# Time warping from both ends: forward and backward halves on separate partition halves, products with column groups in turn

### What does this kernel compute?

```python
D = jnp.sqrt(jnp.maximum(aa + bb - 2.0 * ab, 0.0))          # 64 x 256 distances
R[i, j] = D[i, j] + min(R[i-1, j], R[i, j-1], R[i-1, j-1])   # cost table, row by row
path = backtrack(R)                                          # diagonal, then up, then left
expanded[j] += small[i]    for every (i, j) on the path
x = x + tanh(gate) * expanded
```

### What was edited?

The 8 forward halves now lie on partitions 0 to 63 and the 8 reversed ones on 64 to 127 (the host lays out the context accordingly). TensorE reads tokens forward only, and takes the four column groups in turn inside each of the four accumulation steps. ACT turns the reversed half of the squared distances while it clamps them (two half-height Relus per row of the table in place of one), copies the reversed halves' last row turned onto partitions 0 to 63 for the join (a shuffle on DVE before), and turns the reversed halves' masks ahead of the second set of products. Those now put the two halves of a sequence into different banks, 8 banks in all, so DVE makes eight additions to `x` in place of four.

```diff
             pe.wait_ge(sem("dt_ctx"), 1)
-            for k in range(KR):
-                for q in range(4):
-                    if k == 0:
-                        pe.wait_ge(sem("ln_done"), 4 * NC + q + 1)
-                    for e in range(4):
-                        ins = nc.tensor.matmul(ps[q * 32:(q + 1) * 32, k, 0:S], ctx_pairs[:, e, q, k, :],
-                                               tokens_of_seq(xn, 2 * q + e // 2, e % 2), start=(e == 0), stop=(e == 3))
+            def compared(out, stationary, tokens, ready, count):
+
+                for e in range(4):
+                    for quad in range(4):
+                        b = quad % 2 * 4 + e
+                        if ready is not None and e % 2 == 0 and quad < 2:
+                            pe.wait_ge(sem(ready), count + b // 2 + 1)
+                        ins = nc.tensor.matmul(ps[quad * 32:(quad + 1) * 32, out, 0:S], stationary(quad, e), tokens[:, b * S:(b + 1) * S],
+                                               start=(e == 0), stop=(e == 3))
                 ins.then_inc(sem("dt_products"), 1)
...
+            compared(0, lambda quad, e: ctx_pairs[:, e, quad, 0, :], xn, "ln_done", 4 * NC)
+            compared(4, lambda quad, e: C("sequences")[:, e * 32:(e + 1) * 32], sc1, "dt_squares", 0)
+            for k in range(1, KR):
+                compared(k, lambda quad, e: ctx_pairs[:, e, quad, k, :], xn, None, 0)
...
                 pe.wait_ge(sem("dt_on"), KR - k)
+                pe.wait_ge(*need("dt_turned", KR - k))
                 for e in range(4):
-                    for q in range(4):
-                        rows = slice(q * 32, (q + 1) * 32)
-                        on = ta[rows, k, :] if e % 2 == 0 else backwards(ta[rows, k, :])
-                        ins = nc.tensor.matmul(bank(q)[:, e // 2 * S:(e // 2 + 1) * S], ctok[rows, e, k * P:(k + 1) * P], on,
-                                               start=(k == KR - 1 and e == 0), stop=(k == 0), skip_group_check=True)
-                        if k == 0 and e == 3:
+                    for quad in range(4):
+                        h, b = quad // 2, quad % 2 * 4 + e
+                        rows = slice(quad * 32, (quad + 1) * 32)
+                        ins = nc.tensor.matmul(bank(4 * h + b // 2)[:, b % 2 * S:(b % 2 + 1) * S], ctok[rows, e, k * P:(k + 1) * P],
+                                               (ta if h == 0 else turned_on)[rows, k, :], start=(k == KR - 1 and b % 2 == 0),
+                                               stop=(k == 0), skip_group_check=True)
+                        if k == 0 and b % 2 == 1:
                             ins.then_inc(sem("dt_y"), 1)
...
             def rooted(k):
                 act.wait_ge(sem("dt_dist2"), k + 1)
-                nc.scalar.activation(part(dist2, k, DW), part(dist2, k, DW), ACT.Relu).then_inc(sem("dt_clamped"), 1)
+                low, high = part(dist2, k, DW), part(summed, k, DW)
+                nc.scalar.activation(low[0:64, :], high[0:64, :], ACT.Relu)
+                nc.scalar.activation(low[64:128, :], backwards(high[64:128, :]), ACT.Relu).then_inc(sem("dt_clamped"), 1)
...
             straighten(act, 1)
+            act.wait_ge(sem("dt_row"), KR * WAVES)
+            nc.scalar.activation(other[0:64, :], backwards(table[64:128, KR, last:last + S]), ACT.Copy).then_inc(sem("dt_other"), 1)
...
             spread_next(act, 1)
+            for k in range(KR - 1, -1, -1):
+                act.wait_ge(sem("dt_on"), KR - k)
+                nc.scalar.activation(turned_on[64:128, k, :], backwards(ta[64:128, k, :]), ACT.Copy).then_inc(sem("dt_turned"), 1)
...
-            step(nc.vector.stream_shuffle(other, own_row, OTHER_HALF))
             step(nc.vector.tensor_tensor(meet, shifted_row, own_row, ALU.min))
-            step(nc.vector.tensor_tensor(meet, meet, backwards(other), ALU.add))
+            dve.wait_ge(*need("dt_other", 1))
+            step(nc.vector.tensor_tensor(meet, meet, other[upper, :], ALU.add))
...
-            for c in range(NC):
-                dve.wait_ge(sem("dt_y"), c + 1)
-                nc.vector.scalar_tensor_tensor(part(x, c), bank(c), tg[:, 1:2], part(x, c), ALU.mult, ALU.add).then_inc(sem("x_dt"), 1)
+            def add(c, h, count):
+                dve.wait_ge(sem("dt_y"), count)
+                return nc.vector.scalar_tensor_tensor(part(x, c), bank(4 * h + c), tg[:, 1:2], part(x, c), ALU.mult, ALU.add)
+
+            add(0, 0, 1)
+            step(add(2, 0, 2))
+            add(0, 1, 3).then_inc(sem("x_dt"), 1)
+            step(add(1, 0, 5))
+            add(1, 1, 7).then_inc(sem("x_dt"), 1)
+            add(2, 1, 7).then_inc(sem("x_dt"), 1)
+            step(add(3, 0, 7))
+            add(3, 1, 8).then_inc(sem("x_dt"), 1)
```

More of the change, by code:

```diff
@@ L123, in shape_constants @@
     put("sequences", np.broadcast_to(f[None, :] // 32 == f[None, :] % 32 // 8, (P, P)))
-    put("joined", (f[:, None] % 16 == 7) & (x[None, :] % 32 == f[:, None] // 16 * 4 + 2 * (x[None, :] // 32)))
+    put("joined", (f[:, None] % 8 == 7) & (f[:, None] < 64) & (x[None, :] % 32 == 2 * (f[:, None] // 8 + 8 * (x[None, :] // 32))))
     put("origin", np.where(f[:, None] % 8 == 0, 0.0, BIG))
@@ L137 @@
 BLOCK_ABOVE = [i // 8 * 8 + (i + 7) % 8 for i in range(32)]
-OTHER_HALF = [(i + 8) % 32 for i in range(32)]
 ACOLS, ATOT = column_map([("wq", HP * P), ("wk", HP * P), ("wv", HP * P), ("wo", HP * P),
@@ L180, in build @@
             "lo_lnk": ("dt_handed", S // 64 + 6), "lo_pts": ("dt_lrow", 8), "lo_qbd1": ("dt_log", 4), "lo_sqk": ("dt_dist", 4),
-            "dt_clamped": ("gates", 1), "dt_joined": ("mo_gu", NC * (EPAIR + 1)), "dt_start": ("dt_cleared", 1), "ctok_in": ("loaded", 16 * 5),
+            "dt_clamped": ("gates", 1), "dt_joined": ("mo_gu", NC * (EPAIR + 1)), "dt_start": ("dt_cleared", 1), "dt_other": ("small_zeroed", 5), "dt_turned": ("x_a0", NC + 1), "ctok_in": ("loaded", 16 * 5),
             "lo_tables": ("dt_squares", NC), "lo_x": ("dt_dist2", 4), "lo_o2s": ("dt_in3", 16 * 4),
-            "lo_sqq": ("dt_in0", 16), "lo_sub": ("dt_nx0", 16), "lo_xs": ("dt_in1", 16 * 1), "lf_y": ("dt_y", NC), "lf_shifted": ("dt_products", 5),
+            "lo_sqq": ("dt_in0", 16), "lo_sub": ("dt_nx0", 16), "lo_xs": ("dt_in1", 16 * 1), "lf_y": ("dt_y", 2 * NC), "lf_shifted": ("dt_products", 5),
         }
@@ L853, in build @@
         ctx_pairs = big[:, ctx_at:ctx_at + 4 * 4 * KR * 32].rearrange("p (e q k x) -> p e q k x", e=4, q=4, k=KR)
-        TOK_AT = 8192
+        TOK_AT, SUM_AT = 8192, 4096
         ctok = big[:, TOK_AT:TOK_AT + 4 * KR * P].rearrange("p (e f) -> p e f", e=4)
-        assert (KR + 1) * RW <= TOK_AT and ctx_at + 4 * 4 * KR * 32 <= BIG_COLS
+        assert (KR + 1) * RW <= SUM_AT and ctx_at + 4 * 4 * KR * 32 <= BIG_COLS
         def path_tile(v, at):
@@ L876, in build @@
         iota = C("iota")
-        join_at = y[:, 1024:2048]
+        last = 1 + (NBLK - 1) * CW
+        other = y[:, 1024:1024 + S]
+        meet, diag, eq = (y[0:64, 1024 + i * S:1024 + (i + 1) * S] for i in range(1, 4))
+        summed = big[:, SUM_AT:SUM_AT + KR * S]
+        turned_on = path_tile(big, SUM_AT)
         DCH = KR
@@ L881, in build @@
         NEXT_GROUPS = (7, 8), (6, 7), (4, 6), (1, 4)
[L883 to L889, removed]
         def backwards(v):
@@ L896, in dtw_pe @@
             pe.wait_ge(sem("dt_ctx"), 1)
-            for k in range(KR):
-                for q in range(4):
-                    if k == 0:
-                        pe.wait_ge(sem("ln_done"), 4 * NC + q + 1)
-                    for e in range(4):
-                        ins = nc.tensor.matmul(ps[q * 32:(q + 1) * 32, k, 0:S], ctx_pairs[:, e, q, k, :],
-                                               tokens_of_seq(xn, 2 * q + e // 2, e % 2), start=(e == 0), stop=(e == 3))
-                ins.then_inc(sem("dt_products"), 1)
-                if k == 0:
-                    for q in range(4):
[L907 to L911, removed]
+            def compared(out, stationary, tokens, ready, count):
[6 more added lines that the diff above has]
+                                               start=(e == 0), stop=(e == 3))
+                ins.then_inc(sem("dt_products"), 1)
+            compared(0, lambda quad, e: ctx_pairs[:, e, quad, 0, :], xn, "ln_done", 4 * NC)
+            compared(4, lambda quad, e: C("sequences")[:, e * 32:(e + 1) * 32], sc1, "dt_squares", 0)
+            for k in range(1, KR):
+                compared(k, lambda quad, e: ctx_pairs[:, e, quad, k, :], xn, None, 0)
             pe.wait_ge(*need("dt_joined", 1))
             for h in range(2):
-                ins = nc.tensor.matmul(bank(5)[0:AWAY, 0:1], C("joined")[:, h * AWAY:(h + 1) * AWAY], ends[:, h:h + 1],
+                ins = nc.tensor.matmul(bank(5)[0:AWAY, 0:1], C("joined")[0:64, h * AWAY:(h + 1) * AWAY], ends[0:64, h:h + 1],
                                        start=(h == 0), stop=(h == 1))
@@ L990, in squared @@
                 dve.wait_ge(sem("dt_products"), k + 2)
```

(36 more changed lines are left out.)

### What does the profiler show before the change?

The page is one execution under the profiler, slowest core; times in us unless marked ns, Lnnn a source line. Parts: engine busy times, 40 slices in busy tenths (PEclk is TensorE's granted clock), DMA queues, the critical chain, the costliest instruction groups (busy, mean ns, idle before and its releaser), DMA issues.

```text
span 865.8 us, 13364 instructions; the slowest of 8 cores (861.5 to 865.8 us)
## 1 busy us (share of the span) xinstructions
PE 647.0 (75%) x4845; PEld 401.1 (46%) x4846; DVE 596.5 (69%) x1266; ACT 476.0 (55%) x820; POOL 279.9 (32%) x243
## 2 busy tenths in 40 slices
PE   4798898959990008326878764579999999999995
PEld 1455343534350005105445321247777777777774
DVE  1677364864237894988557449468888888888883
ACT  3467636601251013572679456157777877777774
POOL 0455000471120000000366204155555555555550
PEclk9789999979995558655979967589999999999998
DMA  7185000000101100000000030031141414140110
GB/s 196 65 285 205 1 0 0 1 0 1 40 10 28 27 3 1 0 0 1 1 1 2 1 122 0 7 135 35 48 146 30 147 33 160 32 160 22 31 34 22
DMA packets 13280, 43.99 MB, mean 51 GB/s; under 512 B 3888, under 2 KB 5280, under 8 KB 10912
## 3 DMA queue, kind: packets, MB, share of 16 engines
q1 hardware_dynamic: 11088, 31.63, 11.6%
q10 hardware_dynamic: 2128, 11.52, 3.8%
HBM read 33.12 MB, written 0.13 MB: 38 GB/s over the span
## 4 chain that ended last, share of the span: by engine, by line
PE 59%; DVE 22%; ACT 11%; issue 5%; DMA 1%; POOL 1%; ACTq 0%; DVEq 0%; SPq 0%
PE ps L1697 5%; PE ps L358 4%; PE ps L249 4%; PE ps L1761 3%; PE ps L252 3%; PE ps L1796 3%; PE ps L365 3%; PE ps L1821 2%; PE ps L1844 2%; PE ps L1733 2%; PE ps L1801 2%; PE ps L1741 2%; PE ps L1789 2%; DVE big L1039 2%; PE ps L902 2%
## 5 line engine op out<-in xcount | busy, mean ns | idle before, releaser
L470 POOL TENSOR_TENSOR scratch<-scratch,small 128x1024 f32<-128x1024 f32 x32 | 60.8, 1902 | 45.8 <-DVE small L525 45.8
L2123 POOL TENSOR_TENSOR scratch<-big 128x512 f32<-128x512 f32 x24 | 35.5, 1479 | 102.4 <-issue 93.1
L2475 POOL TENSOR_SCALAR x<-x,small 128x512 f32<-128x512 f32 x4 | 6.2, 1564 | 173.2 <-DVE small L2521 173.2
L259 ACT ACTIVATE scratch<-ps 128x512 f32<-128x512 f32 (+1 forms) x34 | 19.8, 582 | 76.0 <-PE ps L249 76.0
L270 DVE TENSOR_TENSOR xn<-ps,scratch 128x512 f32<-128x512 f32 (+1 forms) x33 | 22.1, 680 | 55.2 <-ACT scratch L265 55.1
L1697 PE MATMUL ps<-big 128*128 128x128 f32 x384 | 51.5, 284 | 2.2 <-ACT big L1939 2.2
L1697 PEld LDWEIGHTS ps<-big 128*128 128x128 f32 x384 | 48.2, 197 | 9.9 <-issue 8.6
L525 DVE TENSOR_REDUCE small<-scratch 128x16 f32<-128x1024 f32 x32 | 39.0, 1218 | 16.2 <-ACT scratch L448 15.4
L358 PE MATMUL ps<-constants,scratch 128*128 128x128 f32 x256 | 39.3, 303 | 11.0 <-ACT scratch L419 9.6
L414 ACT ACTIVATE big<-ps 128x1024 f32<-128x1024 f32 x32 | 32.8, 1024 | 22.7 <-PE ps L358 22.6
L2143 POOL TENSOR_TENSOR big<-scratch 128x512 f32<-128x512 f32 x24 | 37.0, 1542 | 25.1 <-DVE scratch L2227 25.1
(11 more groups left out here) (382 smaller groups left out, 1903.7 us busy)
## 6 DMA issues: line engine op xcount, KB each, us to landing
big<-local_attn ACTq DMA_DIRECT2D x4, 2050.0 KB, 8.8
big<-fside SPq DMA_DIRECT2D x8, 1024.0 KB, 6.5
xn<-y SPq DMA_DIRECT2D x24, 192.0 KB, 2.6
big<-local_attn SPq DMA_DIRECT2D x2, 2050.0 KB, 9.0
big<-y SPq DMA_DIRECT2D x24, 128.0 KB, 2.3
weights<-weights_d SPq DMA_DIRECT2D x1, 2164.0 KB, 13.0
big<-local_ffn ACTq DMA_DIRECT2D x4, 537.5 KB, 4.2
constants<-constants_d SPq DMA_DIRECT2D x1, 1356.5 KB, 12.7
```

What stands on the lines that cost most here:

```text
L470: nc.gpsimd.tensor_tensor(by_head(prob[j % 3]), by_head(prob[j % 3]), per_head(mx[j % 2]), ALU.subtract)\
L2123: nc.gpsimd.tensor_tensor(by_pair(uq), by_pair(q_sw), shared_table(1, blk), ALU.mult).then_inc(sem("lo_uq"), 1)
```

### How long did it take before?

| | |
|---|---|
| median of 3 runs | 866.78 us (865.98 to 867.14) |
| the profiled execution: time, span of its slowest core | 867.59 us, 865.8 us |
| spans of the 8 cores | 861.5 to 865.8 us |
| mean granted TensorE clock by core | 0.862 to 0.872 |
| busy over the span: PE, DVE, ACT, POOL | 75%, 69%, 55%, 32% |
| chain that ended last: PE, DVE, ACT | 59%, 22%, 11% |
| the stage touched, layer norm behind it not counted | about 241 to 339 us |

### What did the forecast say?

The prediction took TensorE's products to bound the first stretch, with ACT the limit once they sped up. Its terms, -6.4 + 0.3 + 0.5 + 0.5 = -5.1 us, gave 861.7 us, between 859.5 and 864.6.

### What happened to the run time?

New time over old: 0.9973, so close to no change.

The changed kernel takes 864.58 us as the median of 20 runs (before: 866.71 us). The ratio is 0.9973, with a 95% interval of 0.9965 to 0.998: 2.3 us faster, less than half of the 5.1 us forecast.

A forecast was written before the change was run, and what follows sets the result against it.

The forecast's parts named there:

- products and distances: Stretch before the dynamic program: first distances about 3 us earlier, ACT's work 8.3 us instead of 11.6; 6.4 us gained.
- join through ACT instead of a shuffle: At the join, ACT's copy behind its own DMA issue replaces the shuffle: about 0.3 us lost.
- first mask turned by ACT: Before the mask products, ACT first turns half of the first masks: 0.5 us lost.
- mask products: Second set of products: they already take row groups in turn and should keep their 9.2 us.
- additions and the layer norm behind them: Eight additions for four; first three start before the last product, second chunk about 0.9 us later, layer norm loses about 0.5.
- The 46 ns a record: Distance products with column groups in turn: spacing taken from 16 records in 1.07 us; a table row costs about 1.5 us.
- The prediction's 117 ns: Distance products one column group at a time, before the change: spacing from 93 records in 11.11 us less 0.38.
- the strongest way to a slower kernel: ACT reading backwards four times slower: Relus give back 5.2 us, join and first mask 2.6; 869.5 us; slower: 0.04.
- what the stage saves is what the kernel saves: Whole kernel: the stage's -5.1 us carries over to the time, 861.7 us; faster by over 0.2%: 0.88.

### Why was the prediction right on the stage and wrong on the time?

The forecast was 861.7 us (859.5 to 864.6), 5.1 us less than before. Measured were 864.58 us and a ratio of 0.9973, 2.3 us less. The direction held and the size didn't: taking the column groups in turn, less what the rest of the change costs, made the stage 5.0 us shorter in the mean over the cores, as forecast, but the slowest core, which sets the time, kept only 2.4 us of it.

**The main cause of the gain was named rightly: taking the four column groups in turn.** Put alone into the kernel before, with tokens still read backwards for half of the products, this order brings 861.52 us (ratio 0.9944) and 7.0 us in the mean over the cores. Taken out of the changed kernel, it leaves 871.14 us (ratio 1.0051). In one order the records of the products start two at a time, 112 ns each on average, in the other four at a time, 54 ns each, whatever the reading direction.

**The forecast sum for the stage held: -5.1 us, and measured -5.0** at the start of the next feed-forward stage, counted on each core from the mark, the last matmul of one line in the stage in front (mean over the 8 cores of one execution of each kernel). Its terms, forecast and measured:

| step | forecast | measured |
|---|---|---|
| products and distances | -6.4 | -6.8 |
| join through ACT instead of a shuffle | +0.3 | +0.5 |
| first mask turned by ACT | +0.5 | +0.4 |
| mask products | 0 | -0.2 |
| additions and the layer norm behind them | +0.5 | +1.1 |

That the sum came out so close is in part luck, as two errors of opposite sign nearly cancel. The first term came out 0.4 us better: the first distances were read 2.7 us earlier, not 3.1, and the work from there to the copies took 4.0 us less, not 3.3, because ACT finished in 7.6 us and not 8.3. The 46 ns a record that the prediction took from 16 records in attention was a misreading: those also start four at a time, 216 to 240 ns from set to set, but in 16 records there are only three such steps, and the prediction divided their time by 15. At 54 ns a table row takes 1.7 us and not 1.5; ACT was the limit by then, as forecast, so this cost nothing. The prediction's 117 ns is likewise 112, as 3 of the 96 records are missing from the trace. The additions were mis-sized: the forecast held that the first three start before the last product, but only two did so before it ended. With the third the layer norm's start came 0.6 us later, a term that had been put at nothing, and the second chunk, ready 1.44 us behind the first, cost the other 0.5 us, as forecast. ACT read backwards at the same price as forward (0.41 and 0.42 us for 256 elements on 64 partitions), so the strongest way to a slower kernel didn't come about. (The four Relus at 1.7 us in place of 0.42 would have given back 5.1 us, not 5.2.)

**The step that failed is the last one: that what the stage saves is what the kernel saves.** The prediction took the sum for the stage off the time of before, with nothing but a wider range for the clock, and put what happens behind the stage, and how far the cores part, at nothing. Over all runs the spans of the 8 cores fell from 862.4 to 858.2 us in the mean, 4.2 us; in the two profiled executions 0.7 of the stage's 5.0 was already lost before the last stage began. But the time is that of the slowest core, and the slowest core fell only from 864.7 to 862.3 us, as the distance between the slowest and the fastest went from 4.3 to 8.1 us.

The cores part further behind the changed stage. Here are two cores of the changed kernel, each read in the same stretches counted from the end of the stage in front (219.7 us on core 2, 223.5 us on core 4): the mask products, the end of the next feed-forward stage, the layer norm and projections behind it, and the attention. First core 2, with a span of 854.4 us, then core 4, with 861.8 us; PEclk is the granted clock of the stretch, 1.00 being the upper of its two levels (2.4 GHz) and 0.50 the lower (1.2 GHz):

```profile
core 2 of [0, 1, 2, 3, 4, 5, 6, 7], span 854.4 us
core 2: us, PE busy (x) PEld busy (x) DVE busy (x) ACT busy (x) POOL busy (x), PEclk, DMA share, GB/s
314.70:324.70 10.00, 8.94 (x128) 8.27 (x128) 4.05 (x14) 2.92 (x5) 0.00 (x0) 0.74 0.01 2
...
384.70:399.70 15.00, 10.03 (x104) 8.79 (x103) 13.37 (x27) 4.10 (x3) 0.00 (x0) 0.77 0.00 1
399.70:409.70 10.00, 8.05 (x35) 4.91 (x36) 4.60 (x10) 5.36 (x7) 3.45 (x3) 0.83 0.00 0
...
429.70:449.70 20.00, 17.72 (x184) 10.71 (x183) 13.01 (x12) 17.41 (x19) 12.31 (x9) 0.93 0.01 1
```

```profile
core 4 of [0, 1, 2, 3, 4, 5, 6, 7], span 861.8 us
core 4: us, PE busy (x) PEld busy (x) DVE busy (x) ACT busy (x) POOL busy (x), PEclk, DMA share, GB/s
318.50:328.50 10.00, 8.67 (x128) 7.89 (x128) 4.60 (x15) 2.92 (x5) 0.00 (x0) 0.79 0.01 2
...
388.50:403.50 15.00, 10.75 (x100) 9.70 (x98) 13.07 (x26) 3.75 (x2) 0.00 (x0) 0.61 0.00 1
403.50:413.50 10.00, 7.67 (x33) 4.84 (x32) 4.57 (x9) 4.50 (x5) 1.81 (x2) 0.61 0.00 0
...
433.50:453.50 20.00, 17.25 (x158) 10.58 (x155) 10.67 (x10) 16.55 (x18) 11.43 (x8) 0.78 0.00 1
```

Core 4 had the higher clock in the mask products (0.79 against 0.74) and began the next stage 0.6 us earlier than core 2. Then it was granted 0.61 where core 2 had 0.77 and 0.83, and 0.78 where core 2 had 0.93. At the first product of the last stage it stood 338.4 us from its mark, core 2 334.7. All 8 cores of this execution fall close to three such values (334.7, 336.6 and 338.4 us), while those of the kernel before lie between 339.9 and 341.5. Of the 7.4 us between the spans of cores 2 and 4, 3.8 us was there at the mark already (219.7 and 223.5 us), and 3.6 us came behind it. The cores of the kernel before also reach the mark at different times, up to 5.3 us apart, but the four late ones (221.1 to 225.0 us) then took 640.2 to 640.8 us and the four early ones (219.7 to 220.2 us) 641.8 us, so that a part of the difference cancelled there.

That the spread belongs to the kernel is shown by runs on one chip, where the cores of the kernel before lay 4.2 us apart and those of the changed kernel 7.6 us. That it swings with the length of the stage is what padding the join (the meeting of the two halves) points to, where TensorE waits anyway. Without padding the cores lay 8.1 us apart in 16 runs (864.58 us) and 7.6 us in five more (862.99 us). With 1.8 us of repeated comparisons they lie 4.2 us apart, and the kernel takes 863.0 us, no more than without; but this one was never timed on one chip with the kernel without padding, so the chip may have a share in this. With 3.6 us they lie 8.0 us apart again, and the kernel takes 867.36 us. The mean over the cores rises as one would think: 858.2, 859.2, 861.2 us. A change of 5 us in the middle of the kernel, then, moves the clock's rises and falls behind it against those in front, and on some cores what is lost in front and behind adds up. This last sentence is my reading: the runs show the spread, the clocks of the stretches and where the cores part, but no run set the clock of a core at will.

### What carries over to other kernels?

Accumulating matmuls that fill only 32 columns did best here in an order in which the column groups alternate. This is a change of two loops, and it was worth more alone (7.0 us in the mean over the cores, ratio 0.9944) than with the new layout around it (4.2 us, 0.9973), so try the smallest edit that has the effect first, and charge every helper operation that a wider rewrite puts behind the stage. When several cores run and the slowest counts, read a change on all of them: here the mean over the cores showed what the stage gained (4.2 us), and the time (2.3 us) mixed it with how far the cores happened to part. A pad of 1.8 us in a place where it can do no good is a cheap test of whether a small gain or loss is of this kind, if both kernels are timed on the same chip.

### What did the runs show of the hardware?

- With four column groups in turn, fp32 records of 128x256 with 32 columns of weights start four at a time, every 216 ns (54 ns a record); with one group after another two at a time, every 224 ns (112 ns a record): a factor of 2.1. The granted clock was 1.00 in both. The Trainium skill ("TensorE: Matmul & The Clock Gate", section "Measured speedup vs the span model") gives 2.38 times for three column tiles of 32 with 512 elements. The trace agrees that column tiles overlap, but with a smaller factor, though there are four. In the attention stage the same shape also starts four at a time, 216 to 240 ns apart. Dividing the length of a short run by its records makes them look closer (46 ns for 16) than they are.
- Reading the moving operand backwards cost TensorE nothing: 93 records took 5.57 us with half of the tokens backwards, and 95 took 5.55 us with all forward. ACT's reversed reads cost nothing either (0.41 us backwards, 0.42 us forward).
- Half the partitions didn't make an operation shorter: ACT's Relu of 256 elements took 0.42 us on 128 partitions and 0.42 and 0.41 us on each 64, and DVE's addition in the join 0.42 us on either.
- TensorE does next to nothing for some 69 us of the changed stage (0.96 us busy), and yet the kernel with 1.8 us more of this had its cores 4.2 us apart at the end in place of 7.6 to 8.1 (on another chip), and with 3.6 us more 8.0 us.
